# A ternary feed-forward and full attention joined in one block, worked by sequence

## What was changed

The two stages become one, `ffn_and_full_attention`, without the meeting of engines between them. The feed-forward runs as two passes, one per sequence (class `TernaryPasses`). The last stage of the kernel has the same form of feed-forward by sequence, and its class `NormQueue` is only moved up in the file. The first sequence is normalised again and prepared for attention at the beginning of the second pass: four units, two value products. The first 19 steps of maxima (`EARLY = 2 * T + 3`) stand between the halves of the second pass's last ten groups of hidden products. The second sequence's four units, two turns and two value products stand in loop steps 1 to 8, and so no maxima are issued in loop steps 0 to 7. The feed-forward's hidden values lie in the upper half of the two stacks. The late units' parts go to a spare piece of the area, one place for two units; unit 6's high copy therefore waits for the stores of units 4 and 5. A normalisation of sums keeps its reciprocal on VectorE, one step later; its four products go to GpSimd. The attention's weights are fetched inside the block.

The diff, cut to its core:

```diff
+class TernaryPasses:
...
+    def hid_bank(self, n):
+        return self.core.psum[:, 4 + n % 3, :]
+    def down_bank(self, u):
+        return self.core.psum[:, 6 + u % 2, :]
...
-    STEPS, AHEAD, LAG, RING = PAIRS * T, T + 3, 2, 6
+    STEPS, AHEAD, EARLY, LAG, RING = PAIRS * T, T + 3, 2 * T + 3, 2, 6
...
+        spare = base + 2 * TOKENS
+        late_parts = core.areas[area][:, spare:spare + 3 * CHUNK].bitcast(BF16).rearrange("p (u i n) -> p u i n", u=2, i=3)
+        gate, scaled = part_a, part_b[:, 0, :].rearrange("p (j n) -> p j n", j=PER_CHUNK)
+        ha, hb = (t[:, H // 2:H, :].rearrange("p h n -> p (h n)").bitcast(F32).rearrange("p (i m n) -> p i m n", i=2, m=TF_PARTS)
+                  for t in (stack_q, stack_k))
...
+        def store_late(sp, u):
+            b, which, c = UNITS[u]
+            sp.wait_ge(*split.at(u + 1))
+            for i in range(3):
+                sp.dma_start(parts_dram[b, which, i][:, c * CHUNK:(c + 1) * CHUNK], part_chunk(u, i)).then_inc(stored[which].handle, 16)
...
+                if s == 0 or s == EARLY:
+                    pe.wait_ge(*product_read.at((3 if s == 0 else 7) + j))
...
+        LATE_TURNS, LATE_PRODUCTS, LATE_VALUES = {1: 6, 2: 7}, {2: 4, 3: 5, 4: 6, 5: 7}, {4: 2, 6: 3}
+        LATE_HIGH, LATE_MIDDLE = {3: 4, 4: 5, 5: 6, 7: 7}, {4: 4, 5: 5, 6: 6, 8: 7}
...
+        def dve_invert(dve, g):
+            dve.wait_ge(*turned_taken.at(g + 1))
             if g:
                 dve.wait_ge(*normed.at(g))
+            nc.vector.reciprocal(rec[:], turned_sums[:, :, :, D]).then_inc(inverted.handle, 1)
+        def pool_normalise(pool, g):
+            pool.wait_ge(*inverted.at(g + 1))
+            for n in range(4):
+                last = nc.gpsimd.tensor_tensor(normed_part(g, n), turned_sums[:, :, n, 0:D], rec[:, :, n:n + 1].to_broadcast([P, 4, D]),
+                                               ALU.mult)
+            last.then_inc(normed.handle, 1)
...
-                pe.wait_ge(*normed.at(PER_SEQ + c + 1))
+                pe.wait_ge(*normed.at(PER_SEQ))
...
+                    if g == 1:
+                        norm.pool_root(pool, 6)
+                        norm.pool_root(pool, 7)
+                        for u in range(4, len(UNITS)):
+                            third(u)
+                    if g >= 2:
+                        pool_normalise(pool, g - 2)
...
+                    if u < 2:
+                        pe.wait_ge(*ffn.gated.at(ffn.units * TF_PARTS))
+                    elif u in (4, 5):
+                        pe.wait_ge(*max_read.at(2 * EARLY - 5 + u))
...
+                for at in range(ffn.groups):
+                    n = 2 * (at - FIRST_MAXIMA)
+                    ffn.pe_group(pe, 1, at, slice(0, 2))
+                    if n > 0:
+                        maxima(n - 1)
+                    ffn.pe_group(pe, 1, at, slice(2, 4))
+                    if n >= 0:
+                        maxima(n)
+                    if at < 2:
+                        product(2 + at)
+                    elif at < 4:
+                        value_product(at - 2)
+                ffn.pe_down(pe, 2)
+                ffn.pe_down(pe, 3)
                 for s in range(STEPS):
...
-                    if s + AHEAD < STEPS:
-                        for _ in pe_max(pe, s + AHEAD):
-                            pass
+                    if EARLY <= s + AHEAD < STEPS:
+                        maxima(s + AHEAD)
...
+                def high_part(u):
                     act.wait_ge(*rotated.at(u + 1))
+                    if u == 6:
+                        act.wait_ge(*q_stored.at(48 + 96))
                     nc.scalar.copy(part_chunk(u, 0), chunk(u)).then_inc(high.handle, 1)
...
+                for at in range(ffn.groups):
+                    ffn.act_gelu(act, 1, at)
+                    if 2 <= at < 4:
+                        take_values(at - 2)
+                    if at < 3:
+                        high_part(at + 1)
+                        middle_part(at + 1)
...
+                units(range(4))
                 dve.wait_ge(*cleared.at(4))
-                for s in range(STEPS):
+                for s in range(EARLY):
                     dve_max(dve, s, link)
...
+                units(range(4, 8))
+                for s in range(EARLY, STEPS):
+                    dve_max(dve, s, link)
+                    if s >= AHEAD + T + LAG + 3 and (s - AHEAD - LAG - 3) % T == 0:
+                        dve_invert(dve, (s - AHEAD - LAG - 3) // T - 1)
...
                 for g in range(PAIRS):
                     sp_rows(sp, g)
                     if g + 2 < PAIRS:
                         place(sp, g + 2)
+                    if g == 1:
+                        for u in range(4, len(UNITS)):
+                            store_late(sp, u)
...
-          ("L1_ffn", ternary_ffn_and_next_chunks, 1), ("L1_attn", l1_attn, 0), ("L1_ffn", ternary_ffn_and_four_bit_weights, 1),
+          ("L1_ffn", ffn_and_full_attention, 1), ("L1_ffn", ternary_ffn_and_four_bit_weights, 1),
```

495 lines of the change are left out of this document (335 added, 160 removed).

## The computation

```
x = x + 0.5 * _L1_ffn_ref(_layernorm(x, axis=-1), ...)     # first feed-forward
x = x + _L1_attn_ref(_layernorm(x, axis=-1), ...)           # full attention

# _L1_ffn_ref, ternary weights, 128 -> 512 -> 512 -> 512 -> 128
h = jax.nn.silu(_tlin(x, w1_w, w1_s)) * _tlin(x, w2_w, w2_s)
h = jax.nn.gelu(_tlin(h, h1_w, h1_s), approximate=False)
h = jax.nn.gelu(_tlin(h, h2_w, h2_s), approximate=False)
return _tlin(h, w3_w, w3_s)

# _L1_attn_ref, 16 heads of 8 features, every token attends to all 1024 of its sequence
q, k, v = proj(wq, bq), proj(wk, bk), proj(wv, bv)
q = q * cos + _rotate_half(q) * sin          # k likewise
scores = jnp.einsum('bhqd,bhkd->bhqk', q, k) * scale
attn = jax.nn.softmax(scores, axis=-1)
out = jnp.einsum('bhqk,bhkd->bhqd', attn, v)
return out @ wo.T + bo
```

## Baseline

| what | value |
| --- | --- |
| median of 3 runs | 2363.22 us (2360.92 to 2367.59) |
| the profiled execution's own time | 2362.19 us |
| its span in the trace | 2360.3 us |
| PE busy | 2103.0 us, 89% |
| DVE busy | 1551.7 us, 66% |
| ACT busy | 1196.3 us, 51% |
| POOL busy | 518.5 us, 22% |
| mean granted clock of PE | 0.947 |

### Its profile

The page is one execution under the profiler, slowest core; times in us unless marked ns, Lnnn a source line. Parts: engine busy times, 40 slices in busy tenths (PEclk is TensorE's granted clock), DMA queues, the critical chain, the costliest instruction groups (busy, mean ns, idle before and its releaser), DMA issues. The chain is left out here.

```text
span 2360.3 us, 40497 instructions
## 1 busy us (share of the span) xinstructions
PE 2103.0 (89%) x15567; PEld 1162.4 (49%) x15567; DVE 1551.7 (66%) x3059; ACT 1196.3 (51%) x2166; POOL 518.5 (22%) x836
## 2 busy tenths in 40 slices
PE   6998997896998998899699999989957957999999
PEld 3765665573765666345222222234535735455454
DVE  7986996557997896403788888540196777057650
ACT  4774773354775774311277777832143643242521
POOL 4431430213331440001643434000014110000000
PEclk9999999897999999999699999999978977999999
DMA  4000000001000000000311112000000110000000
GB/s 145 4 6 3 4 6 8 2 3 51 4 7 3 3 5 5 27 0 1 105 40 48 50 38 52 2 10 0 5 0 10 35 51 10 0 1 0 1 9 9
DMA packets 47682, 45.17 MB, mean 19 GB/s; under 512 B 33026, under 2 KB 37826, under 8 KB 46722
## 3 DMA queue, kind: packets, MB, share of 16 engines
q1 hardware_dynamic: 38386, 34.90, 4.8%
q0 software_dynamic: 9104, 7.68, 1.3%
HBM read 34.18 MB, written 4.46 MB: 16 GB/s over the span
## 5 line engine op out<-in xcount | busy, mean ns | idle before, releaser
L2310 DVE TENSOR_REDUCE fa_top<-psum 128x1 f32<-128x1024 f32 x256 | 299.4, 1217 | 44.3 <-PE psum L2209 44.3
L2286 ACT ACTIVATE fa_prob<-psum 128x512 f32<-128x512 f32 x512 | 275.2, 597 | 92.8 <-PE psum L2251 92.5
L758 POOL TENSOR_TENSOR turn_a<-turn_a,turn_b 128x1024 f32<-128x1024 f32 x64 | 151.4, 2365 | 268.3 <-DVE turn_b L978 268.3
L2177 POOL DMA_DIRECT2D area_a<-fa_parts_dram x240 | 133.2, 558 | 137.3 <-issue 137.0
L2251 PE MATMUL psum<-fa_stack_q,fa_stack_k 74*128 74x512 bf16 x512 | 156.9, 389 | 4.7 <-ACT fa_prob L2286 2.3
L549 DVE TENSOR_TENSOR scaled<-psum,area_b 128x512 f32<-128x512 f32 x8 | 5.5, 692 | 213.1 <-PE psum L518 213.1
L2264 PE MATMUL psum<-fa_prob,fa_pair_v 128*32 128x512 f32 x1024 | 137.2, 608 | 0.0
L775 PE MATMUL psum<-area_a,zt 128*128 128x512 f32 x256 | 129.5, 628 | 4.1 <-ACT zt L1193 2.7
L3601 PE MATMUL psum<-hidden_a,area_b 128*128 128x512 f32 x256 | 112.5, 592 | 0.0
L3601 PE MATMUL psum<-hidden_b,area_b 128*128 128x512 f32 x256 | 111.5, 592 | 0.0
L2207 PE MATMUL psum<-fa_stack_k,fa_stack_q 64*128 64x512 bf16 x256 | 87.2, 406 | 26.9 <-DVE fa_top L2310 19.9
(11 more groups left out here) (400 smaller groups left out, 4596.0 us busy)
## 6 DMA issues: line engine op xcount, KB each, us to landing
area_b<-in_L_ffn SPq DMA_DIRECT2D x2, 2888.0 KB, 9.7
fa_stack_q<-fa_parts_dram SPq DMA_DIRECT2D x144, 32.0 KB
fa_stack_k<-fa_parts_dram SPq DMA_DIRECT2D x144, 32.0 KB
area_a<-fa_parts_dram POOLq DMA_DIRECT2D x120, 32.0 KB, 2.3
fa_parts_dram<-fa_prob SPq DMA_DIRECT2D x12, 256.0 KB, 2.8
area_a<-in_L_ffn SPq DMA_DIRECT2D x1, 2482.0 KB, 18.1
moved_halves<-y SPq DMA_DIRECT2D x16, 127.0 KB
area_a<-fa_parts_dram POOLq DMA_DIRECT2D x120, 16.0 KB, 2.2
```

The source lines that it names most:

```text
L758: nc.gpsimd.tensor_tensor(turn_a[:], turn_a[:], turn_b[:], ALU.add).then_inc(rotary_sums.handle, 1)
L2177: pool.dma_start(to[at:at + D, :, :], parts_dram[b, which, pair[which]].rearrange("(h d) t -> d h t", d=D)[:, 2 * q:2 * q + 2, tokens]).th ...
L2286: nc.scalar.activation(prob[:, (2 * s + j) % RING, half * CHUNK:(half + 1) * CHUNK], slot_bank("scores", n), ACT.Exp, scale=float(D) ** -0 ...
L2310: nc.vector.tensor_reduce(top[:, g % 2, j, t:t + 1], psum[:, 2 * j:2 * j + 2, :].rearrange("p a n -> p (a n)"), AX.X, ALU.max, negate=True ...
```

## On the chip

Run time went down by 1.3%.

The changed kernel takes 2332.24 us (median of four runs, 2330.51 to 2333.61) against 2362.19 (2360.92 to 2367.59); the ratio is 0.9867, its 95% interval 0.9854 to 0.9881. That is 30.0 us less by the medians, against a forecast of 2327 and a range of 2315 to 2341. The profiled execution after has a span of 2331.8 us, 28.5 less than before.

A forecast was written before the change was run, and what follows sets the result against it. TensorE was taken to bound the kernel except in 62 us between two stretches. The terms 39.0 - 13.1 - 0.5 + 9.1 + 2.0 = 36.5 off 2362.19 gave 2325.7, forecast as a median of 2327, range 2315 to 2341.

The forecast's parts named there:

- first score: Start of the attention loop's scores: at 1135.2 us against 1174.14 before, 39 us earlier.
- interleaving: Second pass, half groups alternating with maxima: 2.38 us a step, 42.8 for eighteen, plus 1.1 for two row conversions.
- first eleven steps: Loop steps 0 to 10: 44.1 us against 30.95, 13.1 lost, including a ScalarE stall of 4.5 and 2 for clock.
- pair 3's second stack, step 13: GpSimd's DMA issues behind the late third parts: pair lands by L+51, step 13 asks at L+50.2; 0.5 us lost.
- later pairs with turned outputs: Later loop: 13 pairs gain 0.70 us each, 9.1, plus 2.0 from shorter waits for the turned output.
- Up to the second pass: Feed-forward's opening and first pass unchanged in pace; the second pass begins at T = 1052.3 us.
- half groups over 2.6: Interleaved second pass: half groups taking over 2.6 us were named as a sign that the forecast was wrong.
- Rival (b): Loop, unit 6's high copy: no stall, so 4.2 us and the clock's 2 come back; time 2321, chance 0.14.
- Rival (a): Later loop: pairs give nothing back and late units cost more; without 9.1 and 2.0 the time is 2338, chance 0.17.
- clock rival (c): Interleaved second pass: waits bring TensorE to half clock, making the kernel slower, 2399 us; chance 0.05.
- Rival (d): Interleaved pass: work only moved, half groups take 4.0 us, time 2356 or no change; chance 0.03 each.
- VectorE beside GpSimd: Late third parts beside VectorE's additions: if each held one up for 1.16 us, time 2331 rather than 2327.

The follow-up runs named there:

- by_quarters: Changed kernel with one tile of maxima behind each quarter of a hidden group, instead of two tiles behind each half group; 2333.78 us.
- short_reduction: Changed kernel with the first nineteen steps of maxima reducing only 256 of 1024 scores per tile, leaving part of the maxima out; one run, 2329.56 us.
- own_count: Changed kernel with a separate semaphore for unit 4's stores, so unit 6's high copy waits for unit 4 alone; 2337.61 us.
- parts_on_vector: Changed kernel with the high and middle copies of units 4 to 7 moved from ScalarE to VectorE, and a separate semaphore for unit 4's stores; 2324.39 us.
- normalise_on_vector: Changed kernel with the normalisation's four products given back from GpSimd to VectorE, behind the reciprocal at the later step; 2337.51 us.
- filled_wait: Changed kernel with twelve further TensorE products in the stall at unit 6, in step 6 ahead of the last score; 2332.81 us.
- filled_longer: Changed kernel with eighteen further TensorE products in the stall at unit 6, so that TensorE does not idle there; 2330.26 us.

## Looking back

### Why the prediction was right, and where it was off

**The sign and the mechanism** were right. The second pass hides nineteen steps of maxima, the preparation of the first sequence and its stores; TensorE keeps its clock there; the later pairs give their part. By the landmarks of the table, with the same cuts:

| step of the prediction | forecast | measured | |
|---|---|---|---|
| first score | -39.0 | -34.9 (-37.1 from the span's start, of which 2.2 lie ahead of the stage) | interleaving mis-sized |
| first eleven steps | +13.1 | +15.8, with the second trace of after +14.2, with that of before 4.8 less | clock mis-sized |
| pair 3's second stack, step 13 | +0.5 | 0 | no wait there |
| later pairs with turned outputs | -11.1 | -9.5 | counted twice |
| end of the loop | 0 | +4.2, second pair of traces -4.0 | the clock, by chance |

**Up to the second pass.** Forecast was its start at 1052.3, measured is 1050.93; from the stage's first turn that is 100.1 and 100.9. The first maximum came 31.84 us later, against 31.5. That they lie so close is luck. I had TensorE asking for it at T+30.9 and waiting 0.6 for the chain of splitting, stores and transfers. The chain was through about 1.0 earlier than forecast, at T+30.5, and TensorE came 0.9 later than forecast and did not wait; in by_quarters the first maximum starts at T+30.98, again without a wait. Most of the 0.9 is in the two value products: 2.03 each, where I had put 1.7.

**The interleaving** is the first mis-sized term. Forecast were 42.8 for eighteen steps and 1.1 for two row conversions, 43.9; measured are 46.45, the conversions included, and the maxima end at T+78.8 for T+75.8. I had taken VectorE for the bound, with 2.28 a step and 0.10 for its hand-overs. The step that failed is TensorE's: its own work is 2.45 a step by short_reduction, 0.17 more than I had, or 3.1 in all, for the change from a hidden product to a tile. VectorE adds 0.13 on average, 2.3 in all, where I had 2.9 with the conversions. My bounds (2.28 to 4.0) held it, and the rule of choice, the value near the lower end, was right. But "half groups over 2.6" had been named as the sign of a wrong forecast, and nine of the eighteen are over it: six at 2.63, one at 2.70, two at 2.95.

**The first eleven steps.** The stall was forecast at 4.5 us and TensorE's idle time at 4.2; they are 4.02 and 3.24. Without the clock the forecast was 42.1; measured is 46.7 less 4.8, 41.9. That is closer than its parts: steps 0 to 4 took 19.2 for 18.4 and the others 22.7 for 23.7. The clock is the second mis-sized term: I added 2 with bounds of 0 and 5, and it is 4.8 in the first trace, next to the upper bound, and 3.3 in the second. I had priced it by 3.74 us of idle time and its short half clock ahead of the stage's projections; here it lasted 13.7 us in one trace, 10.2 in the second and 17 in own_count. Rival (b), in which there is no stall, is refuted by the row. The 4.2 and 2 that it would have given back are less than the stall and its clock cost: parts_on_vector wins 9.5.

**The later pairs.** 22.45 became 21.76, 0.69 for a forecast of 0.70. But the gain is in eleven plain pairs (7.6, less 0.4 for two pairs of 21.94 and 21.98); the two pairs with turned outputs went from 24.47 and 24.38 to 23.27, 1.2 and 1.1 in all. I had counted 0.70 and 1.0 for each of them, yet in these pairs the wait for the turned output stood in the place of the wait for the maxima. Rival (a), that the later pairs give nothing back, is refuted by the pairs themselves, 21.76 in both traces after against 22.45 in both before. The reason that I gave, that it is GpSimd that takes the work, is half of it: the later step alone gives 0.35 (normalise_on_vector).

**The clock rival (c)** did not come: TensorE was busy 46.27 of 47.0 us at 1.00. **Rival (d)**, no overlap, is refuted by the 2.58.

**VectorE beside GpSimd.** The prediction took up a rule by which the late third parts would hold VectorE up. Of the four late subtractions on GpSimd only one met a VectorE instruction on SBUF: 1.23 us at 1158.02 where the same takes 0.69 at 1165.12. The measured price is 0.54 us, off the path. The Trainium skill (SBUF — State Buffer, Who interferes with whom) says that the pair of ports that VectorE shares with GpSimd is an exclusive lock, and of VectorE's two-port modes that whoever issues first keeps it for the whole instruction while the other blocks. If that holds for two inputs in SBUF as well, the estimate for the subtraction's end is 1157.55 + 1.15 + 0.69 = 1159.39, and it ended at 1159.25: the trace agrees within 0.14. The 4.6 us that I had worked out for this rule at its worst did not come, since three of the four had no such company. The next third part, from 1160.53 to 1161.69, ran beside two of VectorE's products that read a PSUM tile, and these kept their 0.75 and 0.74 (1160.69 and 1161.35); so did those in parts_on_vector (1151.48 and 1152.14).

**The sum** was 36.5; the terms as measured, without the chance at the end, make 34.94 - 15.76 + 9.50 = 28.68, and the medians say 30.0. With the second trace of one kernel or of both the middle term is 9.4 to 14.2, so it is in part luck that the two agree so well.

### What to carry to other kernels

When work is put between two kinds of products, count the changes of kind on TensorE as a cost of its own, and make them as few as the other engine's slack allows. A short stall in front of a busy stretch is to be priced with the clock that it brings down, which here cost 3.3 to 4.8 us beside a stall of 4.7; moving the copies that stall off the queue that feeds TensorE gave both back. And where an engine has a small surplus in one step of a period, look first for a step in which its partner is busy with something else: a shift by one step won 0.3 us a pair for nothing.

### What the runs showed of the hardware that I had not expected

- From the start of fp32 128x512 products to the start of the bf16 64x512 tile behind them it takes about 0.2 us longer than to a product of their own kind (1.91 for two instead of 1.72, 1.06 for one instead of 0.86).
- With a stall of 3.2 to 3.6 us TensorE's granted clock was at 0.50 for 6.8 to 13.7 us (six traces), although it was busy nearly all the while behind the stall; with one of 1.98 us for 17 (own_count). With 0.85 us idle in two pieces it fell all the same, with none it stayed at 1.00. At the loop's end a wait of 1.5 to 2.1 us brought it down in six of ten traces with such a wait and not in the other four. What decides there stays open.
- VectorE copies 128x512 f32 to bf16 from SBUF in 0.43 us, ScalarE in 0.62.
- The store of a pair's rows, the same transfer each time, was landed about 1.45 us after issue for most pairs of the changed kernel (mostly 1.8 to 1.9 in the kernel before), but 2.6 to 3.3 us after it for both of the last two pairs in each of the ten traces in which TensorE waits there, before and after the change. In filled_wait it was the stores of the 13th and 14th pair of sixteen (2.92 and 3.08; TensorE waits 0.63 and 0.42 for them), in filled_longer that of the 13th (2.71, a wait of 0.77), and in neither TensorE waits for the last rows. What holds these stores up stays open.
